# A scan layer whose input is scaled by b times c, a bias sum held back to the gate product, a layer norm finished on VectorE, and pipelined experts

## The chip, the cores and the metric

The kernel runs on one core of a Trainium2 chip as one program. The metric is the device time of an execution in microseconds.

## The reference, cut to what matters

The input is one sequence of 4096 tokens with 256 channels. Six layers follow one another, each adding to the running value `x`:

```python
x = x + 0.5 * ffn(layernorm(x))
x = x + scan_layer(layernorm(x))        # ends in a layer norm of its own
x = x + 0.5 * ffn(layernorm(x))
x = x + 0.5 * slots(layernorm(x))
x = x + attention(layernorm(x))
x = x + 0.5 * slots(layernorm(x))
```

The scan layer, cut:

```python
u, v = split(x @ in_proj_w + in_proj_b)
v = conv3(silu(v))                       # depthwise, along the tokens
h[t] = a * h[t-1] + ssm_b * v[t]         # a = sigmoid(logit_a), per channel
y[t] = ssm_c * h[t] + ssm_d * v[t]
out = (u * silu(y)) @ out_proj_w + out_proj_b + residual
return (out - mean) * rsqrt(var + eps) * ln_w + ln_b
```

The slot layer lets 16 slots attend to all tokens, sends each slot through its own expert, and lets all tokens attend to the slots. An expert is `(silu(h @ W1 + b1) * silu(h @ Wg + bg)) @ W2 + b2` with W1 and Wg of 256x1024 and W2 of 1024x256, all float32.

## The kernel before, in words

`X` holds the running value in SBUF, 32 tiles of 128 tokens by 256 channels. Work goes in 8 chunks of 512 tokens (`NCH`), four tiles each (`TPC`), mostly two chunks to a hardware loop iteration, with buffers of two parities. Each engine has a program of its own; the order on an engine is the written one, and semaphores tie the engines together. Layers are separated by barriers at the end of a block. `KD` is 2, the halves of the 256 channels.

**The scan layer** (`scan_layer`, L390) works with channels on the partitions. TensorE turns normalised chunks (L156) and projects them (L493). ScalarE stores the turned chunk (L420), u (L426), silu of v (L429), the convolution's first tap (L434) and the scan input `bv = ssm_b * v` (L443). GpSimd computes `dv = ssm_d * v` (L523). VectorE normalises a chunk ahead (L148), does the other two taps (L567, L570), the scan (L577), which carries its last column to the next chunk, and the output `ssm_c * h + dv` (L582). When the scan has ended, the second half of the layer starts: ScalarE applies silu to y (L461) and normalises the residual into `rn` (L466), GpSimd adds the output bias to `rn` (`residual`, L528), VectorE multiplies by u (`gate`, L612), TensorE projects (L503), VectorE adds `rn` and the projection in PSUM to give H (L621) and takes H's mean and variance (`stats`, L164 to L171). H lies in the memory of `uT`, called `Hb`. H is normalised only in the next layer.

**The feed-forward layer** (`ffn`, L183) is used twice; `inst` is 0 or 1. Per chunk TensorE does the up products (L267), turns the next chunk (L156) and does the down products (L275); ScalarE applies relu (L243); VectorE normalises the next chunk (L148), stores the turned chunk (L349), and, when the down products have ended, adds them to X (L366), adds the bias (L369) and takes the statistics for the next layer. In instance 1, H is finished three chunks ahead by two engines: VectorE normalises it (`norm_H`, L315) and GpSimd does the other three steps: X plus `ln_b` (L295), H times `ln_w` (L298), and their sum (L300), after which VectorE takes the statistics. Three calls of `norm_H` stand before the loop. Because the loop is uniform, chunks wrap round at the end and are normalised again without need.

**The experts** (`experts`, L859) run once in each slot layer, in four groups g of four experts. Weights come from HBM in 24 units of 2 MB through a ring of 6 (`unit_loads`): per group two halves each of W1, Wg and W2. The first six are requested a stage earlier, and each further one when TensorE has used the unit six places before it. Per group TensorE does the up products with W1 and with Wg (L940), VectorE and ScalarE store them (L1039, L899), TensorE picks out each expert's own rows (L954), VectorE adds the bias (L1041), ScalarE applies silu (L901), VectorE multiplies (L1045), TensorE does the down products with W2 (L962) and VectorE stores them (L1030). The groups run one after the other.

Steps of one engine that follow each other on the same data wait through the helper `Steps` (L52).

Of the kernel before, what the change touches and what calls it, by code (L numbers as in the profile page):

```python
# [7 lines left out]
ALU = mybir.AluOpType  # L8
ACT = mybir.ActivationFunctionType
AX = mybir.AxisListType  # L10
ds = bass.ds

P = 128
# [37 lines left out]
STATS = 5  # L51

# [48 lines left out]
def program(nc, A, out, ctx):  # L101
# [81 lines left out]
    def ffn(inst, W):  # L183
# [5 lines left out]
        with nc.Block() as block:  # L189
# [98 lines left out]
            if inst == 1:  # L288
                @block.gpsimd
                def _(pool):  # L290
                    with pool.Fori(0, NCH) as n:
                        hc = Hb[:, ds(n * TPC, TPC), :]
                        xc = X[:, ds(n * TPC, TPC), :]
                        steps = Steps(pool, sem("fin_step"), 3 * n)
                        steps.add(nc.gpsimd.tensor_tensor(xc, xc, lnb[:, None, :].to_broadcast([P, TPC, D]), ALU.add))  # L295
                        pool.wait_ge(sem("H_normed"), n + 1)
                        pool.sem_inc(sem("H_seen"), 1)
                        steps.add(nc.gpsimd.tensor_tensor(hc, hc, lnw[:, None, :].to_broadcast([P, TPC, D]), ALU.mult))  # L298
                        steps.wait_alone()
                        nc.gpsimd.tensor_tensor(xc, xc, hc, ALU.add).then_inc(sem("fin_done"), 1)  # L300
                    pool.wait_ge(sem("chunk_stats"), b10 + NCH)
                    pool.sem_inc(sem("fin_done"), 2)

            @block.vector
            def _(dve):
# [5 lines left out]
                def norm_H(n):  # L311
# [32 lines left out]
                PER = 1 + STATS * (1 + inst)  # L344
# [6 lines left out]
                def chunk(n, par):  # L351
                    steps.at = n * PER
# [18 lines left out]
                    if inst:  # L371
                        norm_H(n + 3)
# [11 lines left out]
                with dve.Fori(0, NCH // 2) as i:  # L384
                    chunk(2 * i, 0)
                    chunk(2 * i + 1, 1)

    def scan_layer(W):  # L390
# [7 lines left out]
        with ExitStack() as s2:  # L398
# [7 lines left out]
            bv, dv = ([W["hT"][:, 4 * par + 2 * m:4 * par + 2 * m + 2, :] for par in range(2)] for m in range(2))  # L406
# [4 lines left out]
            with nc.Block() as block:  # L411
                @block.scalar
                def _(act):
# [24 lines left out]
                    def scan_input(n, par):  # L438
# [3 lines left out]
                        for k in range(KD):  # L442
                            i = nc.scalar.activation(bv[par][:, k, :], vT[:, k, ds(n * CH, CH)], ACT.Copy, scale=col(SB, k))  # L443
                        i.then_inc(sem("bv_ready"), 1)

                    turned(0, 0)
# [29 lines left out]
                    act.sem_inc(sem("gate_ready"), 1)  # L476

# [39 lines left out]
                def _(pool):  # L517
                    def terms(n, par):
                        pool.wait_ge(sem("y_done"), n)
                        pool.wait_ge(sem("conv_done"), n + 2)  # L520
                        pool.sem_inc(sem("conv_seen"), 1)
                        for k in range(KD):
                            i = nc.gpsimd.tensor_tensor(dv[par][:, k, :], vT[:, k, ds(n * CH, CH)], col(SD, k).to_broadcast([P, CH]), ALU.mult)  # L523
                        i.then_inc(sem("dv_ready"), 1)

                    def residual(n, par):
                        pool.wait_ge(sem("rn_ready"), n + 1)
                        nc.gpsimd.tensor_tensor(rn[:, par, :, :], rn[:, par, :, :], ob[:, None, :].to_broadcast([P, TPC, D]),  # L528
                                                ALU.add).then_inc(sem("rnb_ready"), 1)

                    with pool.Fori(0, NCH // 2) as i:
                        terms(2 * i, 0)
                        terms(2 * i + 1, 1)
# [5 lines left out]
                def _(dve):  # L539
# [4 lines left out]
                    s.add(nc.vector.memset(decays[:, :, :], 1.0))  # L544
                    s.wait()
                    dve.sem_inc(sem("conv_done"), 1)
# [26 lines left out]
                    def scan(n, par):  # L573
# [75 lines left out]

    def unit_loads(sp, inst, ring, units):  # L650

        for u in units:
            g, kind, half = u // 6, u // 2 % 3, u % 2
# [205 lines left out]
    def experts(inst, ring, zs, rsum, xq, xb, xm):  # L859

        W = dW
        with ExitStack() as s5:
# [19 lines left out]
            with nc.Block() as block:  # L882
# [9 lines left out]
                def _(act):  # L892
# [3 lines left out]
                    for g in range(GROUPS):  # L896
                        act.wait_ge(sem("g_up"), g0 + g + 1)
# [6 lines left out]
                def _(pe):  # L904
# [23 lines left out]
                    def arrived():  # L928
                        before = inst * ((UNITS - u % RING + RING - 1) // RING)
# [942 lines left out]
```

## Time and profile before

| | |
|---|---|
| time, median of 3 runs | 4222.41 us (4219.52 to 4222.53) |
| the profiled execution's own time | 4221.39 us |
| its span in the trace | 4219.6 us |
| TensorE (PE) busy | 3907.2 us, 93% |
| VectorE (DVE) busy | 3299.7 us, 78% |
| ScalarE (ACT) busy | 2513.4 us, 60% |
| GpSimd (POOL) busy | 340.8 us, 8% |
| mean granted TensorE clock | 0.946 |

The time is that of one whole execution; the span is from the first to the last instruction in the trace. Busy times are sums over the span and say nothing about one stage. The attention layer fills most of the span. In a timeline each row is one instruction, or some of one kind merged (xcount), with its start, its length in us, and in brackets how long the engine had been idle and who ended that. "PE ps L275" is TensorE's operation of line 275 that writes the tile ps.

### The profile page before, as it was taken

The page shows a single profiled execution, that of the slowest core. Times are in us where ns is not written, and L with a number is a line of the kernel's source. Part 1 is how long each engine was busy: PE and PEld are TensorE (multiplying, and loading weights), DVE is VectorE, ACT ScalarE, POOL GpSimd, SP SyncE. Part 2 cuts the span into 40 slices and gives each one's busy share as a digit, 9 for nine tenths or more (in the row PEclk, how much of TensorE's full clock was granted, in tenths as well). Part 3 has the DMA queues.
Part 4 walks back from the last instruction along what each step waited for, and adds up shares of the span by engine and source line. Part 5 has one row for each costly group of instructions (what it writes and reads, how often), then busy time and mean ns, then how long its engine had stood idle before and what let it go on. Part 6 is the DMA issues. An engine that isn't in the chain of part 4 may idle for free. (4 is left out here: it accounts for less than half of the span.)

```text
span 4219.6 us, 76531 instructions
## 1 busy us (share of the span) xinstructions
PE 3907.2 (93%) x25948; PEld 1537.5 (36%) x25948; DVE 3299.7 (78%) x5709; ACT 2513.4 (60%) x4706; POOL 340.8 (8%) x401
## 2 busy tenths in 40 slices
PE   8985798878889999999999999999999999998878
PEld 5643465545512222222222222222222222224546
DVE  3248554327789999999999999999999999963416
ACT  1234112202607888888888888888888888885202
POOL 0013310001630000000000000000000000000001
PEclk9997899878959999999999999999999999999879
DMA  3000003350411101101101101101011011002261
GB/s 96 0 0 0 0 0 119 122 238 22 138 34 24 31 5 28 31 5 28 31 5 28 29 7 28 25 12 27 13 24 27 5 30 29 5 9 98 110 276 40
DMA packets 85534, 187.62 MB, mean 44 GB/s; under 512 B 20472, under 2 KB 45592, under 8 KB 82248
## 3 DMA queue, kind: packets, MB, share of 16 engines
q1 hardware_dynamic: 85320, 184.35, 14.5%
q8 instruction: 185, 3.03, 0.3%
q14 instruction: 29, 0.24, 0.0%
HBM read 162.39 MB, written 17.04 MB: 43 GB/s over the span
## 5 line engine op out<-in xcount | busy, mean ns | idle before, releaser
L1754 DVE TENSOR_REDUCE mp<-ps 128x1 f32<-128x512 f32 x4096 | 2538.2, 682 | 49.8 <-PE ps L1640 33.0
L1559 ACT ACTIVATE pb<-ps 128x512 f32<-128x512 f32 x4096 | 2113.1, 604 | 546.4 <-PE ps L1705 546.2
L1640 PE MATMUL ps<-k_high,q_high 64*128 64x512 bf16 x4096 | 1437.8, 388 | 36.1 <-DMA k_high<-qk_parts 25.0
L1705 PE MATMUL ps<-q_high,k_high 64*128 64x512 bf16 x4096 | 1310.9, 379 | 0.0
L1700 PE MATMUL ps<-q_rest,k_rest 35*128 35x512 bf16 x4096 | 1225.2, 380 | 0.0
L1660 PE MATMUL ps<-pb,vst 128*32 128x512 f32 x8200 | 1092.1, 605 | 0.7 <-ACT pb L1559 0.7
L1700 PEld LDWEIGHTS ps<-q_rest,k_rest 35*128 35x128 bf16 x4096 | 305.2, 93 | 989.8 <-ACT pb L1559 838.7
L1640 PEld LDWEIGHTS ps<-k_high,q_high 64*128 64x128 bf16 x4096 | 383.3, 94 | 636.7 <-DVE mp L1754 493.5
L1705 PEld LDWEIGHTS ps<-q_high,k_high 64*128 64x128 bf16 x4096 | 382.9, 95 | 100.6 <-issue 0.3
L243 ACT ACTIVATE hT<-ps,b 128x512 f32<-128x512 f32 x128 | 87.9, 687 | 312.0 <-PE ps L267 312.0
L1660 PEld LDWEIGHTS ps<-pb,vst 128*32 128x32 f32 x8200 | 161.3, 108 | 236.1 <-ACT pb L1559 197.4
L267 PE MATMUL ps<-nT,w 128*128 128x512 f32 x512 | 227.3, 603 | 5.9 <-DVE nT L349 5.9
L275 PE MATMUL ps<-w,hT 128*128 128x256 f32 x1024 | 224.8, 380 | 0.0
L275 PEld LDWEIGHTS ps<-w,hT 128*128 128x128 f32 x1024 | 193.3, 190 | 27.2
L366 DVE SCALAR_TENSOR_TENSOR X<-ps,X 128x1024 f32 x16 | 19.6, 1225 | 185.8 <-PE ps L275 185.8
L267 PEld LDWEIGHTS ps<-nT,w 128*128 128x128 f32 x512 | 99.0, 194 | 125.1 <-issue 124.4
L1583 POOL TENSOR_TENSOR osb<-osb,invb 128x512 f32<-128x512 f32 x32 | 40.8, 1274 | 977.4 <-DMA invb<-inverse_sums 977.4
L349 DVE COPY nT<-ps 128x1024 f32<-128x1024 f32 x18 | 22.0, 1220 | 91.7 <-PE ps L156 91.7
L1124 POOL TENSOR_TENSOR X<-X,bo_half 128x1024 f32 x16 | 37.6, 2350 | 673.7 <-DVE s_nbuf L148 371.2
L156 PE MATMUL ps<-ident,nbuf 128*128 128x128 f32 x216 | 33.8, 308 | 61.0 <-DVE nbuf L148 59.9
L164 DVE BATCH_NORM_STATS2 st<-X 128x6 f32 (+1 forms) x200 | 70.1, 413 | 13.8 <-DVEq L70 12.4
L148 DVE TENSOR_SCALAR nbuf<-X,mv,rstd 128x256 f32 (+1 forms) x112 | 73.7, 720 | 7.4 <-DVE rstd L309 3.7
(308 smaller groups left out, 2557.9 us busy)
## 6 DMA issues: line engine op xcount, KB each, us to landing
ring<-in_e_W SPq DMA_DIRECT2D x16, 2048.0 KB, 18.2
ring_again<-in_e_W SPq DMA_DIRECT2D x16, 2048.0 KB, 18.3
ring<-in_e_Wg SPq DMA_DIRECT2D x8, 2048.0 KB, 22.7
k_high<-qk_parts SPq DMA_DIRECT2D x64, 256.0 KB, 4.3
ring_again<-in_e_Wg SPq DMA_DIRECT2D x8, 2048.0 KB, 22.6
qk_parts<-part SPq DMA_DIRECT2D x32, 384.0 KB, 2.6
k_rest<-qk_parts SPq DMA_DIRECT2D x64, 128.0 KB, 5.9
invb<-inverse_sums SPq DMA_DIRECT2D x32, 256.0 KB
```

Of the source, the lines that this page charges most:

```text
L148: last = nc.vector.tensor_scalar(dst[:, t:t + 1, :], src[:, ds(k, 1), :], m[:, ds(k, 1), 0:1], r[:, ds(k, 1)], ALU.subtract, ALU.mult)
L164: i = nc.vector.bn_stats(st6[:, t, :], src[:, ds(chunk * TPC + t, 1), :])
L243: nc.scalar.activation(hT[:, f, :], ps[:, 2 + f % 4, :], ACT.Relu, bias=b1[:, f:f + 1]).then_inc(sem("relu_done"), 1)
L267: i = nc.tensor.matmul(ps[:, 2 + f % 4, :], w1[:, k, f * P:(f + 1) * P], nT[:, par, k, :], start=(k == 0), stop=(k == KD - 1))
L275: i = nc.tensor.matmul(ps[:, 6 + t // 2, (t % 2) * D:(t % 2 + 1) * D], hT[:, f, t * P:(t + 1) * P], w2[:, f, :], start=(f == 0), stop=(f = ...
L1559: nc.scalar.activation(pb[:, (4 * kt + j) % PRING, :], ps[:, SC + j, :], ACT.Exp).then_inc(sem("exp_done"), 1)
L1583: nc.gpsimd.tensor_tensor(osb[:, :], osb[:, :], invb[:, :], ALU.mult).then_inc(sem("out_normed"), 1)
L1640: nc.tensor.matmul(ps[:, bank(slot), :], q_high[rows, b, block:block + P], k_high[rows, b, c:c + CH], start=True, stop=True).then_inc(sem( ...
L1660: i = nc.tensor.matmul(ps[32 * j:32 * j + 32, AV, :], vst[:, kt, :], pb[:, (4 * kt + j) % PRING, :], start=(kt == 0), stop=(kt == KT - 1))
L1700: nc.tensor.matmul(ps[:, SC + j, :], k_rest[r:r + LOW_ROWS, b, keys], q_rest[r:r + LOW_ROWS, b, queries], start=True, stop=False)
L1705: nc.tensor.matmul(ps[:, SC + j, :], k_high[r:r + ROW_TILE, b, keys], q_high[r:r + ROW_TILE, b, queries], start=False, stop=True).then_inc ...
L1754: nc.vector.tensor_reduce(mp[:, tile, c:c + 1], ps[:, MB + (k + phase) % MRING, :], AX.X, ALU.max).then_inc(sem("slot_used"), 1)
```

## The change

Five edits:

1. `bv` becomes `ssm_b * ssm_c * v`, with the product of the two in a new 128x2 tile `through`, made by VectorE at the start of the layer. The scan then yields `ssm_c * h` directly. GpSimd's `dv` goes, and VectorE's output operation becomes `ssm_d * v + scan`, in place in `vT`.
2. GpSimd's `residual(n)` waits for `gated` n+1, VectorE's gate product of the same chunk, as well.
3. ScalarE loads the square-root table at the end of the scan layer.
4. In the second feed-forward layer GpSimd has no work. VectorE's new `finish` does X plus `ln_b`, `(H - mean) * ln_w`, and that times 1/deviation plus X. It stands ahead of each chunk's statistics; the last two chunks are written out without it.
5. The experts' units come in the order W1(0), Wg(0), then for each g from 1 to 3 W1(g), Wg(g), W2(g-1), and W2(3). TensorE does the W1 products of group g+1 ahead of the picks of group g, and the Wg products of g+1 between them and the down products of g. The waits on counts of finished groups become waits on `unit_used`.

```diff
+                def finish(n, steps):
+                    xc = X[:, ds(n * TPC, TPC), :]
+                    steps.add(nc.vector.tensor_tensor(xc, xc, lnb[:, None, :].to_broadcast([P, TPC, D]), ALU.add))
                     for t in range(TPC):
-                        k = (n % NCH) * TPC + t
-                        i = nc.vector.tensor_scalar(Hb[:, ds(k, 1), :], Hb[:, ds(k, 1), :], mvH[:, ds(k, 1), 0:1],
-                                                    rH[:, ds(k, 1)], ALU.subtract, ALU.mult)
-                    i.then_inc(sem("H_normed"), 1)
+                        k = n * TPC + t
+                        i = nc.vector.scalar_tensor_tensor(Hb[:, ds(k, 1), :], Hb[:, ds(k, 1), :], mvH[:, ds(k, 1), 0:1],
+                                                           lnw[:, None, :], ALU.subtract, ALU.mult)
+                    steps.add(i)
+                    steps.wait()
+                    for t in range(TPC):
+                        k = n * TPC + t
+                        i = nc.vector.scalar_tensor_tensor(X[:, ds(k, 1), :], Hb[:, ds(k, 1), :], rH[:, ds(k, 1)],
+                                                           X[:, ds(k, 1), :], ALU.mult, ALU.add)
+                    steps.add(i)
+                    steps.wait()
...
                     reciprocal_of_root(dve, 2, rH)
-                    norm_H(0)
-                    norm_H(1)
-                    norm_H(2)
                 for n in range(2):
...
-                        dve.wait_ge(sem("fin_done"), n + 1)
+                        finish(n, s)
                     stats(dve, s, n)
...
                     turned(n + 1, 1 - par)
-                    if inst:
-                        dve.wait_ge(sem("fin_done"), n + 3)
-                        stats(dve, steps, (n + 2) % NCH)
+                    if inst and more:
+                        finish(n + 2, steps)
+                        stats(dve, steps, n + 2)
...
                     stats(dve, steps, n)
-                    if inst:
-                        norm_H(n + 3)
                     recip(n + 2)
...
-                with dve.Fori(0, NCH // 2) as i:
+                with dve.Fori(0, NCH // 2 - inst) as i:
                     chunk(2 * i, 0)
                     chunk(2 * i + 1, 1)
+                if inst:
+                    chunk(NCH - 2, 0, False)
+                    chunk(NCH - 1, 1, False)
...
-                            i = nc.scalar.activation(bv[par][:, k, :], vT[:, k, ds(n * CH, CH)], ACT.Copy, scale=col(SB, k))
+                            i = nc.scalar.activation(bv[par][:, k, :], vT[:, k, ds(n * CH, CH)], ACT.Copy, scale=through[:, k:k + 1])
...
                     act.sem_inc(sem("gate_ready"), 1)
+                    act.preload_act_table(ACT.Sqrt)
...
-                    def terms(n, par):
-                        pool.wait_ge(sem("y_done"), n)
-                        pool.wait_ge(sem("conv_done"), n + 2)
-                        pool.sem_inc(sem("conv_seen"), 1)
-                        for k in range(KD):
-                            i = nc.gpsimd.tensor_tensor(dv[par][:, k, :], vT[:, k, ds(n * CH, CH)], col(SD, k).to_broadcast([P, CH]), ALU.mult)
-                        i.then_inc(sem("dv_ready"), 1)
-
                     def residual(n, par):
                         pool.wait_ge(sem("rn_ready"), n + 1)
+                        pool.wait_ge(sem("gated"), n + 1)
+                        pool.sem_inc(sem("gate_seen"), 1)
...
+                    s.add(nc.vector.tensor_tensor(through[:, :], c0[:, SB, :], c0[:, SC, :], ALU.mult))
...
-                        dve.wait_ge(sem("dv_ready"), n + 1)
                         for k in range(KD):
-                            i = nc.vector.scalar_tensor_tensor(vT[:, k, ds(n * CH, CH)], hs[:, par, k, :], col(SC, k), dv[par][:, k, :],
+                            i = nc.vector.scalar_tensor_tensor(vT[:, k, ds(n * CH, CH)], vT[:, k, ds(n * CH, CH)], col(SD, k), hs[:, par, k, :],
                                                                ALU.mult, ALU.add)
...
+    def unit_order():
+        order = [(0, 0), (0, 1)]
+        for g in range(1, GROUPS):
+            order += [(g, 0), (g, 1), (g - 1, 2)]
+        order.append((GROUPS - 1, 2))
+        return [(g, kind, half) for g, kind in order for half in range(2)]
...
+                    up(0, 0)
+                    up(0, 1)
+                    for g in range(GROUPS):
+                        if g + 1 < GROUPS:
+                            up(g + 1, 0)
+                        picks(g)
+                        if g + 1 < GROUPS:
+                            up(g + 1, 1)
+                        down(g)
...
+                    save_up(0)
                     for g in range(GROUPS):
                         if g:
                             save_y(g - 1)
...
                         dve.wait_ge(sem("picked"), g0 + g + 1)
...
+                        if g + 1 < GROUPS:
+                            save_up(g + 1)
                         dve.wait_ge(sem("silu_done"), g0 + g + 1)
```

## Rows read from the trace of the kernel before

**Rows 1.** The page's first part: busy us of each engine, share of span, instructions.

```profile
PE 3907.2 (93%) x25948; PEld 1537.5 (36%) x25948; DVE 3299.7 (78%) x5709; ACT 2513.4 (60%) x4706; POOL 340.8 (8%) x401
```

**Rows 2.** Timeline of VectorE, scan loop: start, length, operation, idle before and who ended it.

```profile
297.69 1.37 DVE L148 TENSOR_SCALAR nbuf<-X,mv,rstd 128x256 f32 x4
...
310.50 1.41 DVE L567 SCALAR_TENSOR_TENSOR t<-vT,c,t 128x512 f32<-128x512 f32 x2 [2.08 <-ACT vT L429]
...
316.76 1.89 DVE L582 SCALAR_TENSOR_TENSOR vT<-hs,c,hT 128x512 f32 x2
```

**Rows 3.** The scan's line L577, us 361 to 364, then 301 to 303.3: ns min/median/max.

```profile
L577 DVE TENSOR_TENSOR_SCAN hs<-decays,hs,hT x2: 1251/2292/3334, 358.9 to 362.2; 128x512 f32<-128x512 f32 x2
...
L577 DVE TENSOR_TENSOR_SCAN hs<-decays,hs,hT x2: 1279/1638/1998, 301.9 to 303.1; 128x512 f32<-128x512 f32 x2
```

**Rows 4.** Timeline of VectorE, end of the scan half.

```profile
354.64 4.19 DVE L582 SCALAR_TENSOR_TENSOR vT<-hs,c,hT 128x512 f32<-128x512 f32 x2
358.94 4.51 DVE L577 TENSOR_TENSOR_SCAN hs<-decays,hs,hT 128x512 f32<-128x512 f32 x2
...
364.81 2.35 DVE L612 TENSOR_TENSOR t<-vT,uT 128x1024 f32<-128x1024 f32 x2
```

**Rows 5.** Timeline of GpSimd: a bias sum beside those rows.

```profile
355.94 2.35 POOL L528 TENSOR_TENSOR nbuf<-nbuf,ob 128x1024 f32<-128x1024 f32 x1 [0.50 <-ACT nbuf L466]
```

**Rows 6.** VectorE's groups by shape, us 253 to 424: busy us, mean ns.

```profile
L612 DVE TENSOR_TENSOR t<-vT,uT 128x1024 f32 x8 | 18.0, 2248 | 2.7 <-issue 2.1 <-PE ps L503 0.7
```

**Rows 7.** Timeline of VectorE, output half.

```profile
376.38 2.17 DVE L171 TENSOR_SCALAR mvH<-mv 128x8 f32 x1 [0.17 <-DVE mv L168]
378.46 1.21 DVE L612 TENSOR_TENSOR t<-vT,uT 128x1024 f32 x1
...
384.07 2.68 DVE L612 TENSOR_TENSOR t<-vT,uT 128x1024 f32 x1 [0.72 <-issue]
```

**Rows 8.** Timeline of all engines, first slot layer's last stage.

```profile
991.53 2.36 POOL L1124 TENSOR_TENSOR X<-X,bo_half 128x1024 f32 x1 [9.14 <-DVE s_nbuf L148]
...
992.58 1.22 DVE L1213 TENSOR_TENSOR pr<-ps,mxh 128x1024 f32<-128x1024 f32 x1
```

**Rows 9.** Timeline of TensorE, output half.

```profile
379.73 6.13 PE L503 MATMUL ps<-wo,t 128*128 128x256 f32 x16 [4.06 <-DVE t L612]
```

**Rows 10.** Timeline of ScalarE, start of the second feed-forward layer.

```profile
424.16 1.28 ACT L175 ACT_TABLE_LOAD   x1 [12.64 <-PEq L411]
425.45 0.32 ACT L175 ACTIVATE sd<-mvH,eps 128x32 f32<-128x32 f32 x1
```

**Rows 11.** Timeline of VectorE, start of the second feed-forward layer.

```profile
440.50 1.40 DVE L164 BATCH_NORM_STATS2 st<-X 128x6 f32<-128x256 f32 x4
...
443.44 6.80 DVE L148 TENSOR_SCALAR nbuf<-X,mv,rstd 128x256 f32<-128x256 f32 x4
...
452.80 1.20 DVE L349 COPY nT<-ps 128x1024 f32<-128x1024 f32 x1
```

**Rows 12.** VectorE's groups by shape, us 790 to 810: busy us, mean ns.

```profile
L997 DVE SCALAR_TENSOR_TENSOR rm<-ps,rsum,mask 128x256 f32<-128x256 f32 x2 | 0.9, 480 | 2.3 <-PE ps L908 2.3
```

**Rows 13.** Timeline of VectorE, X updated in chunks 0, 4 and 7, same layer.

```profile
485.93 1.23 DVE L366 SCALAR_TENSOR_TENSOR X<-ps,X 128x1024 f32 x1 [10.33 <-PE ps L275]
...
602.90 1.23 DVE L366 SCALAR_TENSOR_TENSOR X<-ps,X 128x1024 f32 x1 [10.43 <-PE ps L275]
...
688.56 1.22 DVE L366 SCALAR_TENSOR_TENSOR X<-ps,X 128x1024 f32 x1 [10.61 <-PE ps L275]
```

**Rows 14.** Windows, first expert stage: length, busy by engine, PEclk, DMA share, GB/s.

```profile
811.00:906.00 95.00, 75.98 (x547) 40.54 (x540) 11.19 (x22) 4.86 (x7) 0.00 (x0) 0.79 1.00 398
```

**Rows 15.** Timeline of TensorE, group three of the first expert stage.

```profile
896.69 3.57 PE L940 MATMUL ps<-ring,e_hT 128*32 128x512 f32 x16 [3.07 <-DMA ring<-in_e_Wg]
901.60 7.60 PE L954 MATMUL ps<-pick,ug 128*128 128x4 f32 x32 [1.34 <-ACT ug L899]
910.03 5.43 PE L962 MATMUL ps<-ring,ac 128*1 128x256 f32 x64 [0.83 <-DVE ac L1045]
```

More of the change, by code:

```diff
@@ L51 @@
 STATS = 5
+FINISH = 3
 class Steps:
@@ L286, in _ @@
                     chunk(2 * i + 1, 1)
[L288 to L302, printed above, removed]
             @block.vector
@@ L349, in turned, with chunk @@
                     nc.vector.tensor_copy(nT[:, par, :, :], ps[:, 0:2, :]).then_inc(sem("nT_ready"), 1)
-                def chunk(n, par):
-                    steps.at = n * PER
+                def chunk(n, par, more=True):
+                    steps.at = n * PER if more else (NCH - 2) * PER + (n - NCH + 2) * (1 + STATS)
                     dve.wait_ge(sem("rstd_chunk"), b10 + n + 2)
@@ L405, in scan_layer @@
             hs = sb("hs", [P, 2, KD, CH], stack=s2)
-            bv, dv = ([W["hT"][:, 4 * par + 2 * m:4 * par + 2 * m + 2, :] for par in range(2)] for m in range(2))
+            through = sb("through", [P, KD], stack=s2)
+            bv = [W["hT"][:, 4 * par:4 * par + 2, :] for par in range(2)]
             oT = t1
@@ L648, in slots, with units_until @@
             cross(inst, n8, nbuf, nT, xq, xb, xm)
+    def unit_order():
[4 more added lines that the diff above has]
+        return [(g, kind, half) for g, kind in order for half in range(2)]
+    ORDER_OF_UNITS = unit_order()
+    def units_until(g, kind):
+        return ORDER_OF_UNITS.index((g, kind, 1)) + 1
     def unit_loads(sp, inst, ring, units):
         for u in units:
-            g, kind, half = u // 6, u // 2 % 3, u % 2
+            g, kind, half = ORDER_OF_UNITS[u]
             use = inst * 4 * 6 + u
@@ L896, in _ @@
                     for g in range(GROUPS):
-                        act.wait_ge(sem("g_up"), g0 + g + 1)
+                        act.wait_ge(sem("unit_used"), inst * UNITS + units_until(g, 1))
                         act.wait_ge(sem("picked"), g0 + g)
@@ L928, in arrived, with up, picks @@
                     def arrived():
[L929 to L945 removed]
+                        earlier = inst * ((UNITS - u % RING + RING - 1) // RING)
+                        pe.wait_ge(sem(f"unit_loaded{u % RING}"), 16 * (earlier + u // RING + 1))
+                    def up(g, m):
+                        nonlocal u
+                        if g or inst:
+                            pe.wait_ge(sem(("u_saved", "g_saved")[m]), g0 + g)
+                        for k in range(KD):
+                            arrived()
+                            for b in range(2):
+                                for j in range(4):
+                                    i = nc.tensor.matmul(ps[32 * j:32 * j + 32, 2 * m + b, :], hT[:, k, :],
+                                                         ring[:, u % RING, j * F + b * CH:j * F + (b + 1) * CH],
+                                                         start=(k == 0), stop=(k == KD - 1))
                             i.then_inc(sem("unit_used"), 1)
[L947 to L948 removed]
+                            u += 1
+                    def picks(g):
                         pe.wait_ge(sem("u_saved"), g0 + g + 1)
@@ L956, in _, with down @@
                         i.then_inc(sem("picked"), 1)
+                    def down(g):
+                        nonlocal u
                         pe.wait_ge(sem("gated16"), g0 + g + 1)
@@ L1032, in save_y, with save_up @@
                         return i
+                    def save_up(g):
+                        dve.wait_ge(sem("unit_used"), inst * UNITS + units_until(g, 0))
+                        dve.wait_ge(sem("picked"), g0 + g)
+                        nc.vector.tensor_copy(ug[:, 0, :], ps[:, 0:2, :].rearrange("p b c -> p (b c)")).then_inc(sem("u_saved"), 1)
+                    save_up(0)
                     for g in range(GROUPS):
```

30 lines of the change are left out of this document (4 added, 26 removed).

## The prediction, made before the changed kernel had run

> **What bounds the kernel now.** The page's first line has TensorE busy for 93% of the span and VectorE for 78% [rows 1]. Those are means over stages. The edits touch three: the scan layer (253 to 424 us), the second feed-forward layer (424 to 695), and the two expert stages (about 811 to 915 and 3985 to 4090). The long attention stage is not edited, so its TensorE bound cannot give anything back. I read the timeline of VectorE through the scan layer, then GpSimd's and TensorE's beside it, then the start and the repeating chunk of the feed-forward layer, and last TensorE and the DMA share in an expert stage.
>
> In the scan layer the reader is to see VectorE working almost without a gap and its operations having two durations. A scan of 512 columns takes 1251 ns when GpSimd rests and 1998 ns when GpSimd multiplies beside it [rows 3]. In the last two chunks the output pair takes 4.19 us and the scan pair 4.51 while GpSimd adds the bias [rows 4, 5]; in the loop the output pair at 316.76 takes 1.89, and the convolution at 310.50, of the same kind and width but with GpSimd at rest, takes 1.41 [rows 2]. The eight gate products in the repeated shape take 18.0 us, mean 2248 ns [rows 6], though an undisturbed one takes 1.22 (two in 2.35 at 364.81, [rows 4]). Even the copy of eight numbers at 376.38 takes 2.17 us [rows 7]. So VectorE's queue bounds both halves of this layer and GpSimd stretches it.
>
> **The change, part by part.** The sum is made against the profiled execution, 4221.4 us (span 4219.6 plus 1.8 around it), which is 1.0 under the median of 4222.4.
>
> *Scan half.* GpSimd's 16 products go. The factor b times c is one 128x2 product at the start, beside ScalarE's table load: nothing. ScalarE's scaling keeps its shape. VectorE's output operation keeps its kind (two 512-column inputs and a pointer scalar), so its duration is the undisturbed one. Of a chunk's two scans the second is the one stretched, 1998 for 1251 ns: 0.74 a chunk. The output pair costs 1.41 for 1.89 here (2.01 in every other chunk), so 0.5: together 1.27, rounded up for those others. Is that on the path? A pair of chunks runs normalise (297.69), then TensorE and ScalarE, then convolve at 310.50 after a wait of 2.08 on ScalarE, then scan and output (316.76 to 318.65), then the next normalise at once [rows 2]. The part from normalise to convolve, 12.8 us, is untouched. Only one scan and output of each pair lies on the chain; the other lies in front of the 2.08 us wait. So: 1.27 once before the first pair, 1.27 for each of two pairs, 1.27 where the third pair begins, and less 0.4 where the next value projection is late: 4.7. After it there is no wait: scan six gives 0.74, its output 4.19-1.41=2.8, scan seven 4.51-2x1.25=2.0. Sum 10.2; I take 10.1 for small waits that appear.
>
> *Output half.* GpSimd's bias sum now waits for the gate product of its own chunk, so it starts as that product ends and lasts 2.35 [rows 5]. Queued behind it is only the next sum. Beside it lies the sum that makes H (1.21, one input in PSUM), 0.4 of gap, and the statistics, which read one tensor. The trace has GpSimd's 2.36 us sum at 991.53 and VectorE's difference with a PSUM input at 992.58 beside it at 1.22 [rows 8], so I price the overlap at nothing; were it blocked it would cost up to 2.35 a chunk. VectorE needs the bias sum a whole chunk later, so the wait is hidden. Gain: 18.0-8x1.22=8.2 from the gates, 2.0 from the small copy at 376.38. What is late next is TensorE: its 16 products took 6.13 us at 379.73 after 4.06 idle [rows 9], and VectorE's undisturbed chunk is 5.6 (378.46 to 384.07, [rows 7]). I give back 0.5 for the first such chunk. Sum 9.7.
>
> *Square-root table.* It loads before the barrier instead of at 424.16 for 1.28 us, ending in front of the root [rows 10]: 1.3, hidden by VectorE's last statistics.
> The Trainium skill ("ScalarE: Activation LUTs", "What ACT_TABLE_LOAD costs") puts a switch at about 2.66 us, a drain of 1380 ns included. Here the root follows at 425.45, with no drain behind the load; by that rule the gain would be 1.4 larger, and the sum goes by the row.
>
> *H on VectorE, start.* Before, the first transposed chunk is stored at 452.80+1.20=454.0; its normalisation beside GpSimd takes 6.80 instead of 1.37 [rows 11, 2]. Now: the root starts at 424.16 and ends 0.32 later, and the reciprocal after it ends at 424.9 (0.35 and small gaps). One finish is a 1.22 sum, four products of 256 columns, a wait of 0.17, four more and 0.15. The nearest operation of this kind and width takes 0.48, two in 0.88 [rows 12]; four overlapped are 0.88+2x0.40=1.68. The ends are 1.37 (the single-input normalisation) and 3.0 (four of the 512-column kind, 0.75 each). A finish is 4.9 (4.3 to 7.5). Then statistics, root and reciprocal 2.94 (440.50 to 443.44), then 1.38. The second chunk's 4.9+2.94 also stands ahead of the copy. 424.9+4.9+2.94+1.38+4.9+2.94+1.20=443.2. Gain 10.8, the table's 1.3 in it. TensorE's first transposes and first products now lie 7 us apart; I take 0.5 off for the clock. 10.3.
>
> *Loop.* Four chunk pitches from 485.93 to 602.90 are 29.24 each, three from there to 688.56 are 28.55 [rows 13]: GpSimd no longer delays the normalisation, so 4x0.69=2.8. Each loop chunk gains a finish of 4.9, beside TensorE's down products where VectorE waits 10.33. Were that cover gone it would be 6x4.9=29. At the very end VectorE loses its needless normalisation of H, four operations like those of 1.37: 1.3. None of this adds a DMA.
>
> *Experts.* In a stage the DMA share is 1.00, 398 GB/s from 811 to 906 [rows 14]. So 18 units of 2 MB take 95 us, 5.3 each, and the pipelining cannot shorten that. Only the end can move. Before, the 22nd of the 24 units is the second half of group three's gate weights; it lands at 896.7, and from there run 4.9 of products and saving, 7.6 of picks, 0.83, and 5.43 of down products, to 915.5 [rows 15]. In the new order that unit is the 20th, and the 22nd, landing at the same 896.7, is the second half of group two's down weights. From there: 2.7 of down products, 7.6 of picks, 0.83, 5.43, to 913.3; the last unit lands by 907.2, just in time. Gain 2.2, less 0.5 for a lower clock after the idle, 1.7, twice: 3.4 (bounds 0 and 5). The DMA queue keeps at least two units asked for, since TensorE's about 20 us of work a group is less than six units' 32.
>
> Sum: 10.1+9.7+10.3+2.8+1.3+3.4=37.6. 4221.4-37.6=4183.8; on the median's scale 4185.
>
> **The rivals.** *TensorE takes over the output half.* All output products take the 6.13 of that row, 6.2 a chunk with the hand-over, against VectorE's 5.6. For it: the row itself. Against: TensorE idled 4.06 us ahead of it, and will idle less. Six chunks x 0.6 over the measured 5.6, and up to 0.3 a chunk more because alternate chunks lack the 0.5 us at the loop's head: 5 in all, 4190.
> *GpSimd blocks the sum of H.* It would start before that sum and add about 1.5 to each of six. Against: the 992.58 row. 4194.
> *More than forecast:* finishes nearer 4.3, no clock losses: 4179.
> *The ring starves the experts, slower.* A W2 unit now sits in the ring until a group later, and the next load waits for its slot. If the queue then ran empty for one unit's time, 5.3, in each of the eight groups it would cost 42 and leave 4227. For it: the DMA is the stage's bound, so each gap counts in full. Against: six slots hold 32 us of loads and the longest stretch in which TensorE frees nothing is the picks, 7.6. It decides from about 4.7 us a group; more than 5.8 would be slower by over 0.2%.
> *It doesn't do what it says:* the finish doesn't fit under the down products; with 29 lost, 4214.
>
> **How the numbers follow.** Forecast 0.66; TensorE 0.12; blocked H 0.07; more 0.08; starved 0.04; no cover 0.03. Range 4175 to 4197: below, it takes the finish at its lower end and the experts at 5; above, a finish of 7.5 (two on the path, 5) or either of the first two rivals with some loss in the experts. 0.2% (8.4 us) is about what a measurement here tells from no change. Only starving reaches slower; faster 0.94, same 0.03, slower 0.03.
>
> **What would show it.** Scans all near 1.25 us and output operations near 0.75. The first gate near 354.7 instead of 364.81. Gates at 1.22, and GpSimd's sum beginning as a gate ends. No table load after the barrier. The second feed-forward's first stored transpose about 30 us earlier than 454.0, and chunk pitches of 28.6 throughout. In the experts a DMA share still 1.00 and an end 1 to 3 us earlier after the first use of a unit. The forecast is wrong if the sum of H is longer than 1.21, if TensorE's output products stay at 6.1, if VectorE's finishes end after the down products, or if the loads pause.

## The result and the profile after

The changed kernel takes 4174.26 us (median of 4 runs, 4171.44 to 4176.48); beside it the kernel before takes 4221.09 (4219.52 to 4222.53). The ratio is 0.9889 (95% interval 0.9872 to 0.9906): 46.8 us faster where 37 were forecast, and 0.7 us under the low end of the range. Measured once more, in four other executions, it is 4175.87 (ratio 0.9895, 0.9879 to 0.9912), which lies inside the range. The profiled execution takes 4176.48, its span is 4174.7; before they are 4221.39 and 4219.6.

The span can be cut at instructions that both kernels have. Lengths in us:

| stage, with its end | forecast gain | before | after | gain |
|---|---|---|---|---|
| scan half, to the first gate product | 10.1 | 111.52 | 98.69 | 12.8 |
| output half, to the reciprocal of H's deviation (table load included) | 11.0 | 61.00 | 49.56 | 11.4 |
| second feed-forward, to its first stored turned chunk | 9.5 | 28.19 | 17.66 | 10.5 |
| from there to the first addition to X | -0.5 | 31.93 | 31.02 | 0.9 |
| loop, to the fifth addition | 2.8 | 116.97 | 114.37 | 2.6 |
| the tail of the loop and the end | 1.3 | 92.78 | 91.21 | 1.6 |
| first expert stage | 1.7 | 122.20 | 119.92 | 2.3 |
| second expert stage | 1.7 | 122.22 | 119.03 | 3.2 |
| all not edited | 0 | 3532.8 | 3533.2 | -0.4 |

The stages gain 7.7 more than forecast. The scan half carries 2.7 of it, the experts 2.1, and the start of the second feed-forward layer with its first products 2.4. First the timeline of VectorE in the scan loop of the changed kernel (start, length, engine, line, operation, and in brackets the idle time ahead and who ended it), with the first gate products at its end.

```profile
295.50 1.38 DVE L149 TENSOR_SCALAR nbuf<-X,mv,rstd 128x256 f32 x4
...
300.07 2.46 DVE L564 TENSOR_TENSOR_SCAN hs<-decays,hs,hT 128x512 f32<-128x512 f32 x2
302.56 1.42 DVE L568 SCALAR_TENSOR_TENSOR vT<-vT,c,hs 128x512 f32 x2
...
306.64 1.42 DVE L554 SCALAR_TENSOR_TENSOR t<-vT,c,t 128x512 f32<-128x512 f32 x2 [1.38 <-ACT vT L421]
...
313.50 1.38 DVE L149 TENSOR_SCALAR nbuf<-X,mv,rstd 128x256 f32 x4
...
350.48 2.35 DVE L598 TENSOR_TENSOR t<-vT,uT 128x1024 f32<-128x1024 f32 x2
```

Against [rows 2 to 4]: a scan pair takes 2.46 with no stretched one in it, an output pair 1.42, as forecast. But from one pair of chunks (a pass of the loop) to the next, counted from normalisation to normalisation, is 18.0 us (295.50 to 313.50), where before it was 20.9 and the forecast made it 19.6. Of the difference 1.7 lies between normalise and convolve: 11.14 us (295.50 to 306.64) for the 12.8 of [rows 2]. TensorE works in that stretch. Its timeline here, and then before:

```profile
297.02 1.09 PE L157 MATMUL ps<-ident,nbuf 128*128 128x128 f32 x8 [1.44 <-DVE nbuf L149]
297.94 7.03 PE L487 MATMUL ps<-nT,win 128*128 128x512 f32 x16
```

```profile
299.20 1.90 PE L156 MATMUL ps<-ident,nbuf 128*128 128x128 f32 x8 [2.65 <-DVE nbuf L148]
300.89 7.95 PE L493 MATMUL ps<-nT,win 128*128 128x512 f32 x16
```

The same eight turning products and sixteen projections take 1.7 us less, and TensorE was idle for 1.44 instead of 2.65 us ahead of them. The granted clock of the two stretches (from, to, length; busy us and count of PE, PEld, DVE, ACT, POOL; granted clock, DMA share, GB/s), before and then after:

```profile
297.70:310.50 12.80, 10.71 (x33) 6.05 (x34) 10.52 (x17) 6.69 (x11) 3.61 (x2) 0.87 0.00 0
```

```profile
295.50:306.60 11.10, 9.29 (x34) 4.81 (x34) 9.29 (x17) 7.55 (x12) 0.00 (x0) 1.00 0.00 0
```

Before, TensorE stood at 1.2 GHz for part of each pass; after, at 2.4 GHz throughout. That this is cause and not company is for the experiments.

The output half, VectorE, GpSimd, TensorE and ScalarE of the changed kernel in one list:

```profile
367.02 0.17 DVE L172 TENSOR_SCALAR mvH<-mv 128x8 f32 x1 [0.17 <-DVE mv L169]
367.92 1.23 DVE L598 TENSOR_TENSOR t<-vT,uT 128x1024 f32 x1 [0.73 <-issue]
369.19 1.22 DVE L607 TENSOR_TENSOR uT<-nbuf,ps 128x1024 f32 x1
...
373.16 1.23 DVE L598 TENSOR_TENSOR t<-vT,uT 128x1024 f32 x1 [0.23 <-PE ps L497]
...
369.31 2.36 POOL L516 TENSOR_TENSOR nbuf<-nbuf,ob 128x1024 f32<-128x1024 f32 x1 [3.19 <-DVE t L598]
...
363.58 5.38 PE L497 MATMUL ps<-wo,t 128*128 128x256 f32 x16 [2.21 <-DVE t L598]
369.20 3.72 PE L497 MATMUL ps<-wo,t 128*128 128x256 f32 x16 [0.24 <-DVE t L598]
...
390.71 1.28 ACT L470 ACT_TABLE_LOAD   x1 [2.08 <-DVE t L598]
399.68 0.32 ACT L176 ACTIVATE sd<-mvH,eps 128x32 f32<-128x32 f32 x1 [7.69 <-PEq L403]
```

GpSimd's sum starts at 369.31, as the gate product of 367.92 ends, and VectorE's sum of H (369.19, one input in PSUM) is 1.22 beside it: not blocked. The small copy is back at 0.17 from the 2.17 of [rows 7], and chunks take 5.1 to 5.6 by turns (5.24 from 367.92 to 373.16). TensorE's sixteen products take 5.38 once and then 3.72, not the 6.13 of [rows 9]. The table load stands at 390.71, long before the root. The eight gate products, grouped by shape over this stretch (count, busy us, mean ns, idle time ahead), for the 18.0 us of [rows 6]:

```profile
L598 DVE TENSOR_TENSOR t<-vT,uT 128x1024 f32 x8 | 9.8, 1225 | 3.0 <-PE ps L497 2.0 <-issue 1.0
```

The start of the second feed-forward layer and the first addition of its loop, VectorE of the changed kernel:

```profile
400.42 1.22 DVE L298 TENSOR_TENSOR X<-X,lnb 128x1024 f32<-128x1024 f32 x1
401.56 1.66 DVE L301 SCALAR_TENSOR_TENSOR uT<-uT,mvH,lnw 128x256 f32<-128x256 f32 x4
403.26 1.67 DVE L307 SCALAR_TENSOR_TENSOR X<-uT,rH,X 128x256 f32<-128x256 f32 x4
...
416.51 1.19 DVE L339 COPY nT<-ps 128x1024 f32<-128x1024 f32 x1
...
448.72 1.23 DVE L356 SCALAR_TENSOR_TENSOR X<-ps,X 128x1024 f32 x1 [5.56 <-PE ps L276]
```

Four products of a finish are 1.66, where 1.68 had been estimated; a whole finish is 4.5. Four pitches from 448.72 to 563.09 are 28.59 each, and VectorE still waits 5.56 us for TensorE's down products with the finish done: it is hidden.

TensorE at the end of the first expert stage, after:

```profile
855.96 1.91 PE L962 MATMUL ps<-ring,ac 128*1 128x256 f32 x32 [1.50 <-DMA ring<-in_e_W]
...
866.26 6.51 PE L962 MATMUL ps<-ring,ac 128*1 128x256 f32 x64 [0.83 <-DVE ac L1060]
```

As forecast, the landing of the 22nd unit ends the last wait for a load, and half a down product, the picks and a whole down product follow it. The half takes 1.91 instead of the estimated 2.7. Windows: a stretch of loading (DMA share 1.02, 409 GB/s, no pause), the half product (clock 1.00) and the last down products (0.55):

```profile
775.00:850.00 75.00, 61.58 (x404) 32.18 (x400) 7.72 (x17) 3.84 (x6) 0.00 (x0) 0.72 1.02 409
...
855.90:857.80 1.90, 1.84 (x32) 0.73 (x33) 0.00 (x0) 0.00 (x0) 0.00 (x0) 1.00 1.02 403
...
866.20:872.80 6.60, 6.51 (x64) 2.10 (x64) 0.01 (x1) 0.00 (x0) 0.00 (x0) 0.55 0.01 2
```

### The profile page after: what moved, and what is told of

Its sections match the earlier page's. It is cut to its first block and busy times, and to the rows that moved or that the text cites. A ratio compares the mean times of both kernels' runs of the same rounds, so it can differ in the third digit from the quotient of the medians.

```text
span 4174.7 us, 76299 instructions
## 1 busy us (share of the span) xinstructions
PE 3904.8 (94%) x25948; PEld 1532.4 (37%) x25948; DVE 3248.3 (78%) x5720; ACT 2513.8 (60%) x4706; POOL 256.9 (6%) x361
## 5 line engine op out<-in xcount | busy, mean ns | idle before, releaser
L356 DVE SCALAR_TENSOR_TENSOR X<-ps,X 128x1024 f32 (+1 forms) x16 | 19.6, 1225 | 162.0 <-PE ps L276 162.0
L165 DVE BATCH_NORM_STATS2 st<-X 128x6 f32<-128x256 f32 (+1 forms) x192 | 67.5, 414 | 13.4 <-DVEq L71 12.2
## 6 DMA issues: line engine op xcount, KB each, us to landing
ring<-in_e_Wg SPq DMA_DIRECT2D x8, 2048.0 KB, 20.6
ring_again<-in_e_Wg SPq DMA_DIRECT2D x8, 2048.0 KB, 20.6
```

The source lines that it names most:

```text
L165: i = nc.vector.bn_stats(st6[:, t, :], src[:, ds(chunk * TPC + t, 1), :])
```

## The experiments

**Each part alone.** Four kernels each make a part of the change to the kernel before. The diffs from here on are shortened, some to a line of plain formulas. The scan edit alone has no held-back bias sum:

```diff
-  bv = v * col(SB);  dv = v * col(SD) on GpSimd;  y = hs * col(SC) + dv
+  bv = v * through;                               y = vT * col(SD) + hs
```

> The kernel before with the scan edit alone (input scaled by b times c, GpSimd's products gone, output operation in place); GpSimd's bias sum is not held back. Theory C (clock): with the contention gone VectorE reaches the next normalisation sooner, TensorE idles less than 2.65 us ahead of it, its granted clock stays at the full level where before it was 0.87 from normalise to convolve, and the untouched stretch falls from 12.8 to about 11.1 us; a pair of chunks takes about 18.0 us, the first gate product comes 8 to 10 us earlier, and the kernel is 8 to 10 us faster. Rival L (no coupling): the stretch stays 12.8, a pair takes 19.6, and the kernel gains 5 to 6 us; the extra 8 of the changed kernel came from elsewhere. Both: the tail still has an output pair and a scan lengthened by the two bias sums.

Measured: 4208.75 us, ratio 0.9969 (0.9956 to 0.9981), a gain of 12.9 in the median. Its stages put 8.8 of it into the scan half. In its loop a pair takes 18.0 us at a granted clock of 1.00. The end of the scan half is what this edit alone doesn't mend, because the bias sums still run there:

```profile
348.02 4.51 DVE L570 TENSOR_TENSOR_SCAN hs<-decays,hs,hT 128x512 f32<-128x512 f32 x2
352.56 3.31 DVE L574 SCALAR_TENSOR_TENSOR vT<-vT,c,hs 128x512 f32<-128x512 f32 x2
```

The bias sum held back, alone:

```diff
 def residual(n, par):
     pool.wait_ge(sem("rn_ready"), n + 1)
+    pool.wait_ge(sem("gated"), n + 1)
```

> The kernel before with only GpSimd's bias sum held back to the gate product. Both theories: gate products 1.22 us instead of 2.7 to 3.1, worth 10.2 in the output half, and the last scan and output pair of the scan half free of bias sums, worth 3 to 4; the scan loop's pairs stay at 20.8 us with a granted clock of 0.87 from normalise to convolve. 13 to 14 us faster. If the sum of H were blocked by GpSimd (rival of the prediction), it would show above 1.21 us and the gain would be 5.

Measured: 4207.23, ratio 0.9965 (0.9952 to 0.9977). The scan half is 3.5 shorter and the output half 9.2. The eight gates are undisturbed by this one wait: 9.8 us in all, as in the changed kernel.

H finished on VectorE, with the table load and the loop's written-out end:

```diff
-  norm_H(n) on VectorE, three steps on GpSimd, wait for fin_done
+  finish(n) on VectorE;  act.preload_act_table(ACT.Sqrt)
```

> The kernel before with only H finished on VectorE and the square-root table loaded early. 1.3 for the table, 10.5 for the first two chunks, 0 to 1 for TensorE's first products, 2.6 for four chunk pitches, 1.5 at the end: 16 to 17 us faster. By the prediction's own sizes it would be 14.4. Nothing changes in the scan layer but the table.

Measured: 4202.07, ratio 0.9949 (0.9932 to 0.9966). The output half is 1.36 shorter (the table), the start 10.5, the first products 0.9, the loop 2.6, the end 1.6.

The experts alone:

```diff
 up(0, 0); up(0, 1)
 for g in range(GROUPS):
+    if g + 1 < GROUPS: up(g + 1, 0)
     picks(g)
+    if g + 1 < GROUPS: up(g + 1, 1)
     down(g)
```

> The kernel before with only the experts pipelined. By the prediction 1.7 us in each of two stages, 3.4 in all; by the trace of the changed kernel 2.3 and 3.2, 5.4 in all. A DMA share of 1.00 and 18 units in 92 to 95 us as before. If the ring starved, the GB/s of the stage would fall under 398 and it would be slower.

Measured: 4212.38, ratio 0.998 (0.9971 to 0.999). The two stages are 3.2 and 2.7 shorter.

These medians gain 1.7 to 3.8 us more than their stages, and add up to 56.1, 9.3 more than the whole change gains. With the scan edit and with the experts alone the profiled run shows 3.2 and 4.0 of that in the unedited attention stretch (last section); for the rest, 1.7 with the bias sum and 2.6 with the finish, no profile shows where it lies. So the stages are what I add. They come to 44.3; the same stages of the whole change gain 45.3 in one profile and 43.8 in the second. By the stages the parts add, and no part takes from another. What they also show is that the scan half's surplus comes with the scan edit alone. A scan half that nobody edited came out at 111.52 us in the kernel before, 110.70 with the finish alone and 112.00 with the experts alone, so differences in it are good to about 0.8 us.

**Is it TensorE's clock?** My theory after the result: with 1.27 us less of VectorE's work in a pair, TensorE rests 1.44 instead of 2.65 us, keeps 2.4 GHz, and turns and projects 1.7 faster. The rival: ScalarE or VectorE do something in the stretch faster with GpSimd silent, and the clock only goes along. The first test changes the kernel before, in which GpSimd still disturbs VectorE, only on TensorE:

```diff
 # project, kernel before, second chunk of each pair
+if par:
+    for _ in range(2):
+        nc.tensor.matmul(ps[:, 6, :], ident[:, :], win[:, 0, :], start=True, stop=True)
```

Nobody reads these products. The trace has two records for each (x4 for the two).

> The kernel before, with two extra 128x512 products of TensorE after every second chunk's projection, into a PSUM bank that is free then; nobody reads them. They fill 1.7 of the 2.65 us in which TensorE idled ahead of a normalised chunk; VectorE's and GpSimd's work is as before. Theory C (the idle time lets the clock fall): the granted clock from normalise to convolve rises from 0.87 to 1.00, the stretch falls from 12.8 to about 11.2 us, and the first gate product comes 4 to 5 us earlier though work was added. Rival L (the stretch shortened for another reason, such as ScalarE's part): it stays 12.8.

Measured (one execution): 4217.54, with 4222.87 for the kernel before beside it. Timelines of TensorE and VectorE:

```profile
297.02 1.88 PE L499 MATMUL ps<-win,ident 128*128 128x512 f32 x4
299.85 1.09 PE L156 MATMUL ps<-ident,nbuf 128*128 128x128 f32 x8 [0.94 <-DVE nbuf L148]
...
298.34 1.37 DVE L148 TENSOR_SCALAR nbuf<-X,mv,rstd 128x256 f32 x4
309.47 1.41 DVE L570 SCALAR_TENSOR_TENSOR t<-vT,c,t 128x512 f32<-128x512 f32 x2 [0.41 <-ACT vT L429]
312.39 3.19 DVE L580 TENSOR_TENSOR_SCAN hs<-decays,hs,hT 128x512 f32<-128x512 f32 x2
317.55 1.37 DVE L148 TENSOR_SCALAR nbuf<-X,mv,rstd 128x256 f32 x4
```

and the granted clock from normalise to convolve (1.00):

```profile
298.30:309.50 11.20, 8.94 (x29) 4.17 (x28) 10.59 (x18) 6.67 (x11) 3.61 (x2) 1.00 0.00 0
```

VectorE's scans are as slow as before (3.19 the pair), GpSimd works as before (3.61), and yet normalise to convolve takes 11.13, as in the changed kernel, and a pair 19.21. Added work makes the scan half 2.7 us shorter, as much as the surplus and more than the 0.8 by which unedited ones differ. The two passes of the loop give 3.2 of it, and 0.8 is lost ahead of them. The rest of 0.94 us is that of the first pass; in the next it is 0.25, and ahead of the other chunk's turn 1.32 in both. (The start of its second feed-forward layer was 1.9 us shorter too; no run tells why.)

The second test goes the other way: in the changed kernel, VectorE writes a memory block that nobody reads ahead of each `norm`, so that TensorE waits longer.

```diff
+nc.vector.memset(spare[:, 0:1024], 0.0)      # 0.91 us; 0:2048, 1.76 us, in the other
 norm(n + 4, par)
```

> The changed kernel with a 0.9 us memset of a spare tile on VectorE ahead of each normalisation in the scan loop; GpSimd stays idle. TensorE's idle time ahead of the turn grows from 1.4 to about 2.3 us. Theory C: if 2.3 is already enough, the clock falls and a pair takes 18.0+0.9+1.7=20.6; if not, it takes 18.9 and the clock stays 1.00. Rival L: 18.9 in any case.

> The same with a memset of 1.8 us: TensorE's idle time is about 3.2, more than the kernel before had. Theory C: the granted clock falls to 0.87, the stretch from normalise to convolve is 12.8 again, and a pair takes 18.0+1.8+1.7=21.5. Rival L: the stretch stays 11.1 and a pair takes 19.8.

Measured (one execution each): 4186.29 and 4187.24. TensorE, and then the granted clock from normalise to convolve, with 0.91:

```profile
297.87 1.83 PE L157 MATMUL ps<-ident,nbuf 128*128 128x128 f32 x8 [2.33 <-DVE nbuf L149]
299.50 8.01 PE L488 MATMUL ps<-nT,win 128*128 128x512 f32 x16
```

```profile
296.50:309.20 12.70, 10.73 (x33) 6.08 (x34) 9.81 (x19) 6.92 (x11) 0.00 (x0) 0.87 0.00 0
```

and TensorE with 1.76, in two passes that follow each other, with the clock from normalise to convolve in each:

```profile
299.23 1.97 PE L157 MATMUL ps<-ident,nbuf 128*128 128x128 f32 x8 [3.40 <-DVE nbuf L149]
300.99 7.87 PE L488 MATMUL ps<-nT,win 128*128 128x512 f32 x16
...
320.85 1.96 PE L157 MATMUL ps<-ident,nbuf 128*128 128x128 f32 x8 [3.40 <-DVE nbuf L149]
322.60 9.00 PE L488 MATMUL ps<-nT,win 128*128 128x512 f32 x16
```

```profile
297.90:310.50 12.60, 10.90 (x33) 5.96 (x34) 10.60 (x18) 5.87 (x10) 0.00 (x0) 0.86 0.00 0
319.50:333.20 13.70, 11.77 (x33) 6.42 (x34) 10.61 (x18) 5.84 (x10) 0.00 (x0) 0.75 0.00 0
```

With 0.91 us more on the chain a pair takes 20.56, 2.6 more: 1.1 are the memset and its issue, 1.5 are TensorE's, whose clock is back at 0.87. GpSimd is silent here, so the rival is out. With 1.76 the first pair takes 21.61, the 21.5 expected, and the second 22.75. The rest is 3.40 in both, but the projection is 7.87 in the first and 9.00 in the second, so that 1.1 is not the price of a longer rest.

The third puts GpSimd's sixteen products back into the changed kernel, with VectorE's wait for them, their results unread (the diff is that of `terms` and `dv_ready`, turned round).

> The changed kernel with GpSimd's 16 products put back; VectorE still waits for them but doesn't use them. Theory C: the second scan of a chunk takes 1998 ns again, the first output operation 1347, TensorE's idle time is 2.65 and the clock 0.87, a pair takes 20.8; the first gate product is 8 to 9 us later than in the changed kernel. Rival L: only the 1.27 per pair return, 19.3 a pair, 5 us in all.

Measured (one execution): 4179.46, which hides what it cost: the scan half is 8.8 us longer than in the changed kernel, and the unedited attention stretch came out 5 us shorter in this run (see the last section). The scan loop, timeline and clock:

```profile
298.15 1.87 PE L157 MATMUL ps<-ident,nbuf 128*128 128x128 f32 x8 [2.66 <-DVE nbuf L149]
...
312.37 3.19 DVE L576 TENSOR_TENSOR_SCAN hs<-decays,hs,hT 128x512 f32<-128x512 f32 x2
```

```profile
296.60:309.40 12.80, 10.66 (x33) 6.00 (x34) 10.56 (x17) 6.70 (x11) 3.61 (x2) 0.87 0.00 0
```

The stretched scans, the rest of 2.66 us and the clock of 0.87 come back together, and a pair is 20.73.

**A faster version.** Three more edits on the changed kernel: ScalarE instead of VectorE stores the second feed-forward's first turned chunk, so that it doesn't queue behind the second finish; the scan reads v itself, without ScalarE's scaling, the output uses d/(b·c) and the silu multiplies by b·c (which needs a product b·c away from zero); and the last expert group's picks go ahead of the down products before it.

```diff
+act.wait_ge(sem("transposed"), base + 1)
+nc.scalar.activation(nT[:, 0, :, :], ps[:, 0:2, :], ACT.Copy)
...
-scan(decays, bv);  y = vT * col(SD) + hs;  silu(y)
+scan(decays, vT);  y = vT * ratio + hs;    silu(through * y)
...
 # experts, last round:  up(3, 1)
+picks(2);  down(2)   becomes   picks(2) ... picks(3);  down(2);  down(3)
```

> The changed kernel with three more edits, each in another stage. (a) ScalarE, idle there, stores the first transposed chunk of the second feed-forward layer as soon as TensorE has turned it, where VectorE stored it behind the second chunk's finish and statistics: TensorE's 6.57 us of idle time becomes about 1.9, so the layer's first products end 4 to 5 us earlier. (b) ScalarE's scaling of the scan input is dropped: VectorE scans v itself, adds v times d over b times c, and silu's scale restores b times c; by the clock theory TensorE's idle time shrinks further, the clock stays 1.00 and a pair takes 17.0 instead of 18.0 us, 3 us in all; if ScalarE didn't bound the pair it stays 18.0. (c) the picks of the last expert group come ahead of the down products of the group before: by the DMA-bound reading each stage then ends 3 to 4 us earlier, since only half a unit's products lie behind the last landing; if TensorE bounded it the end would not move. Together 13 to 16 us under the changed kernel, about 4160.

> The changed kernel once more, on the chip that runs the kernel above: 4171 to 4177 us. The stage from the experts' end to the next slot layer should differ by up to 5 us from one profile to another without any edit; the edited stages should repeat within 0.5.

Measured: 4169.92 us, ratio 0.9874 (0.9857 to 0.989), with 4175.87, 0.9895 (0.9879 to 0.9912), for the changed kernel beside it. It is the fastest median, 6 us under; the intervals overlap, so the stages have to bear it out. TensorE's first up products in the second feed-forward layer, and its last down products in the second expert stage:

```profile
412.83 16.57 PE L271 MATMUL ps<-nT,w 128*128 128x512 f32 x32 [1.21 <-ACT nT L237]
...
4033.78 1.91 PE L960 MATMUL ps<-ring_again,ac_again 128*1 128x256 f32 x32 [0.54 <-DMA ring_again<-in_e_W]
```

The first edit gives 4.6 us: the first up product starts at 412.83 instead of 417.86, and its stages are 44.07 for 48.68. The second gives next to nothing, a pair of 17.88 where 17.0 was expected: ScalarE did not bound the loop. What bounds it is the chain of one chunk (normalise, turn, project, silu, convolve, scan, output), which no engine alone fills: in the changed kernel TensorE is busy in 16.2 of the 18.0 us of a pass and VectorE in 15.8. That is read from the rows and not tested. The third brings the second expert stage to 116.46, where it now ends half a down product after the very last landing, and the first to 118.60, where the last down products (9.18 us from 857.47) have no wait for a load in front of them; the changed kernel had 119.92 and 118.94, 119.03 and 121.14 in its two profiles. So the first stage gives 0.3 to 1.3 where 3 to 4 were expected. And the unedited stage behind the second experts takes 127.74 here, where the changed kernel had 125.15 and 126.73: taken together the two are 244.20, against 244.18 and 247.87. That the third edit makes the kernel faster is not shown. Of the 13 to 16 us expected, the first edit's 4.6 are what is certain.

## Why the prediction was right, and where it was wrong

**The step that failed** stands in the scan half: "The part from normalise to convolve, 12.8 us, is untouched." It was touched. That stretch is TensorE's, and its length hung on how long TensorE had rested ahead of it: 2.65 us of rest gives 12.8 at a clock of 0.87, 1.44 gives 11.1 at 1.00. Work added to TensorE alone brings the gain about without the edit, a memset on VectorE undoes it with the edit in place. So 1.27 us less on VectorE was worth 2.9 a pair, and the scan half gained 12.8, not 10.1: its two passes gave 3.1 more than forecast, the part ahead of them 0.6 less. I had read the stretch from its two ends on VectorE and never asked for TensorE's durations and clock inside it; the window before has the 0.87 that would have told. The range left it out as well: its low end took in a cheaper finish and better experts, but no gain of clock in the loop. That the miss of the range is only 0.7 us says little; the second median lies inside it.

**The experts** were mis-sized. The mechanism and the last landing are as forecast. The half down product was taken as half of 5.43, 2.7. But those 5.43 were run at a granted clock of 0.66, and the half product runs at 1.00, in 1.91. With 0.8 less in each stage the forecast 3.4 becomes 5.0; the runs gave 5.5 and 4.3 in the two profiles of the change and 5.8 with the edit alone. What scatters is among other things the last down products: 6.51 in the first stage of one profile (clock 0.55) and 5.26 in the other (0.68), 5.03 (0.71) and 6.46 (0.55) in the second stage. And counted with the unedited stage behind it, the second expert stage gains 3.4 in one profile and loses 0.3 in the other, so the second 1.7 of the forecast is shown for the stage and not for the whole time.

**The lower clock after idling** at the start of the second feed-forward had the wrong sign. I took 0.5 off; the first up products got 0.9 shorter (15.83 for 16.76, granted clock 0.88 for 0.83), though TensorE had rested 6.57 us ahead of them instead of 1.88. In the faster version it rested 1.21 and they took 16.57. So here the longer rest is not the dearer one. Why, no run tells.

**The finish**: 4.5 for 4.9. The products were right (1.66 for 1.68); the sum left out that operations that follow each other overlap by about 0.1, and put a wait of 0.17 between the two groups of products where the rows show 0.04. Two stand on the path, so about 0.8 of the 1.0 by which the start gained more than forecast (10.5 for 9.5, without the table) came from here.

**Right**: the undisturbed durations (scans 1.23, outputs 0.71, gates 1.22); the bias sum beside H's sum at no cost; TensorE's output products not taking over, since with less rest between them they ran at 3.72; the gain of the output half (11.4 for 11.0, the table in it); the pitch of 28.6; the hidden finish; loads without a pause. The rivals fell one by one: GpSimd does not block H's sum (1.22 beside 2.36), the DMA share stays at 1.0 with 409 GB/s so nothing starves, and VectorE has 5.56 us to spare in each loop chunk. The first gate came 4.2 earlier than the forecast 354.7, of which 2.7 are the surplus above and 1.5 an earlier start of the layer: in this run TensorE's very first up product starts at 13.87, when its weights have landed, and before at 15.40, when VectorE has stored the turned chunk, behind statistics that began at 11.41 instead of 9.25.
The Trainium skill ("ScalarE: Activation LUTs", "What ACT_TABLE_LOAD costs") adds a drain of about 1380 ns to a table load; moving the load off the path gained 1.27 us in the change and 1.36 with this part alone, so here the 1.28 of the load is all that there was.

## What to carry to other kernels

Before a stretch is called untouched, ask which engine works in it, at what granted clock, and how long that engine rests ahead of it: an edit that shortens the rest of TensorE can pay a second time, and one that lengthens it costs a second time. A slow neighbour shows as two durations of one operation. One wait that moves the neighbour's work to a harmless place (9.8 for 18.0 us over eight gate products here) is as good as taking the work away. And in a chain through several engines, price a saving by the chain's next link, not by how busy the engine is: ScalarE's scaling of the scan input, taken out, gave next to nothing.

## What the runs showed of the hardware

In the scan loop TensorE's clock fell to 1.2 GHz for part of each pass (0.86 or 0.87 from normalise to convolve) in which it had rested 2.33 to 2.66 us ahead of the turn, and stayed at 2.4 GHz where no rest was over 1.44 us, whichever engine made the rest and whatever GpSimd did. It held in every profile: a pair is 20.6 to 20.9 us in the five with a rest of 2.65, 18.0 in the three with 1.44, and 17.9 in the one with 1.32. With 3.40 one pass cost the same as with 2.33 (0.86) and the next more (0.75). In the output half of the changed kernel the sixteen products took 3.72 us after rests of up to 1.84 and 5.38 after 2.21. Not shown is why the up products after 6.57 us of rest ran faster than those after 1.88.

The length of a rest does not settle it alone. The long unedited stretch from the first experts to the second took 3048.2 to 3049.0 us in four profiles (two of them of one part alone, one with GpSimd's products back, one of the changed kernel) and 3052.2 to 3054.9 in the eight others, the kernel before and the changed one among them. No edit sorts the runs into these two, but TensorE's clock does. Some 40 us behind the first experts it does the products of one chunk (line 1166) after a rest of 2.72 us that all twelve profiles have (2.73 in one). TensorE there in the kernel before, then in the second profile of the changed kernel, and the granted clock of the whole group in each:

```profile
959.36 2.05 PE L1166 MATMUL ps<-xq,s_nT 128*128 128x256 f32 x4 [2.72 <-DVE pr L1213]
...
915.22 1.10 PE L1181 MATMUL ps<-xq,s_nT 128*128 128x256 f32 x4 [2.72 <-DVE pr L1228]
```

```profile
959.36:968.53 9.17, 9.17 (x20) 5.06 (x21) 4.05 (x7) 0.95 (x1) 2.34 (x1) 0.51 0.01 2
915.22:920.28 5.06, 5.06 (x20) 3.05 (x21) 4.05 (x7) 0.95 (x1) 0.74 (x1) 1.00 0.00 0
```

The group takes 5.06 us at a clock of 1.00 in just the four short profiles, and 7.7 to 9.2 at 0.51 to 0.63 in the eight others. So after the same rest the clock fell in eight runs and not in four, and that is most of the difference. What decides it no run shows. About 4 us of any one run's time therefore says nothing of the change, and the gain is better read from the stages than from a single time.
